# A feed-forward in another order: turn, Wo product and V2 product moved within a batch's cycle

## The chip, the cores and the metric

The kernel runs on one core of a Trainium2 chip. Its time is the device time of one execution in microseconds (us), and the median of several is compared. Engines are TensorE (PE), VectorE (DVE), ScalarE (ACT), GpSimd (POOL) and SyncE (SP), which issues DMAs. L960 is line 960 of the kernel before; lines of the changed kernel stand some lines lower or higher.

## The reference

One gated block on x of 8 batches x 512 tokens x 256: cross attention with 16 heads on a second input, and then a feed-forward of low rank. The part that matters here is what follows attention:

```python
x = x + tanh(g_xattn) * (attn_out @ Wo.T + bo)
n = layernorm(x)                            # over the 256
P = n @ U1                                  # 256 -> 64
H = gelu(P @ V1 + b1)                       # 64 -> 1024, tanh form
x = x + tanh(g_ffn) * ((H @ U2) @ V2 + b2)  # 1024 -> 64 -> 256
```

## The kernel before

It has three stages: projections of queries, keys and values (to about 103 us), attention (to about 553), and the feed-forward (to the end), a loop over the eight batches, in the order `POST`. Nothing schedules the work but its written order: each engine has its own program, a list of instructions in order, and waits on semaphores. An instruction that waits holds back all behind it on its engine. Only the third stage is changed.

For batch i the third stage does this. The names are those of the helpers in the code.

- SP loads the attention output (`load_values`, L383, into `n_in`) and x (`load_tokens`, L389, into `x3`), two batches ahead. POOL adds the bias row to x (`bias_tokens`, L530).
- `split_values`: ACT writes the high part of the attention output (L730, `n_h`), DVE the low part (L907, `n_l`), so that products can be taken in three passes of a fast format (`three`, L971).
- PE `project_out`: 24 matmuls with Wo into PSUM banks 0 and 1 (L971, `wo_h`, `wo_l`).
- DVE `residual` (L920): x1 = gate * product + x, into `x1`, two batches kept. Then `statistics` (L762, L766), POOL's `reciprocal_root` (L452, L454), DVE's `roots` (L772) and `normalise` (L779, into `xn3`).
- PE `turn_normalised`: eight transposes into banks 2 and 3 (L1115). ACT copies their high part (`narrow`, `xnT_h`, L568), DVE takes the low part (`narrow`, `xnT_l`, L757).
- PE `rank`: six matmuls with U1 into bank 6 (L971, `u_h`, `u_l` in the profile). ACT copies them to `pT`, DVE subtracts the low part (`narrow_rank`).
- PE `up`: V1 in eight tiles f of 128 rows, two matmuls each (L1124), into five banks in turn; ACT takes gelu of each (L746, `hT`). PE `down_pair`: U2 on two tiles (L1130), four pairs, adding up in bank 7. ACT copies bank 7 to `rT` (semaphore `down_copied`).
- PE multiplies `rT` with V2 into banks 0 and 1 (L1159). DVE writes the result `y_out` = gate * product + x1 (L960), after POOL has added the bias row to x1 (`bias_result`, L553, on the kept batch, after `normalise`). SP stores it (L436).

The raw weights V1 and U1 arrive in `y_out` before the loop and are split there. Banks 0 and 1 serve both the Wo product and V2, so each waits until DVE has read the other's result. In one pass of PE's loop over i the order is: five V1 tiles, down pair, two V1 tiles, down pair, one V1 tile, two down pairs, the turn of batch i+1, V2 of batch i, the U1 product of batch i+1, the Wo product of batch i+2.

Of the kernel before, what the change touches and what calls it, by code (L numbers as in the profile page):

```python
# [12 lines left out]
P = 128  # L13
# [38 lines left out]
RING = 8  # L52
STORED = 16
# [9 lines left out]
def flamingo_kernel(nc, x, ctx_t, mask, g_xattn, g_ffn, rel_bias, bias_t, Wq, bq, Wk, bk, Wv, bv, Wo, bo,  # L63
                    U1, V1, b1, U2, V2, b2, out, qk_parts, m_rows, values):

    with ExitStack() as ctx:
# [37 lines left out]
        with ExitStack() as phase:  # L104
            x1 = sb("x1", [P, 2, TT, D], stack=phase)
            n_h = sb("n_h", [P, J, S], F32R, stack=phase)
            n_l = sb("n_l", [P, J, S], F32R, stack=phase)
            xn3 = sb("xn3", [P, TT, D], stack=phase)
            xnT_h = sb("xnT_h", [P, J, S], F32R, stack=phase)
            xnT_l = sb("xnT_l", [P, J, S], F32R, stack=phase)  # L110
            pT = sb("pT", [P, S], F32R, stack=phase)
            rT = sb("rT", [P, S], stack=phase)
            x3 = sb("x3", [P, 2, TT, D], stack=phase)
            y_out = sb("y_out", [P, 2, TT, D], stack=phase)
            n_in = sb("n_in", [P, 2, J, S], stack=phase)
            sb("between", [P, S], stack=phase)
            hT = sb("hT", [P, FJ, S], stack=phase)

# [122 lines left out]
        y_stored = [sem(f"y_stored{u}") for u in range(2)]  # L241
# [49 lines left out]
        def _(sp):  # L291
# [99 lines left out]
            v1_raw = y_out[:, 0].rearrange("p t d -> p (t d)")  # L391
            u1_raw = y_out[:, 1, 0, :].rearrange("p (j r) -> p j r", j=J)

# [34 lines left out]
            for i in range(B):  # L428
                if i + 2 < B:
                    if i == 2:  # L430
                        sp.wait_ge(o_stored[1], STORED * (STEPS // 2))
# [5 lines left out]
            for u in range(2):  # L437
                sp.wait_ge(y_stored[u], 32 * (B // 2))

        @block.gpsimd  # L440
        def _(pool):
# [107 lines left out]
            def bias_result(i):  # L549
                u = i % 2  # L550
                pool.wait_ge(xn3_done, i + 1)
                row = row_b[:, 1:2, :].broadcast_to([P, TT, D])
                nc.gpsimd.tensor_tensor(x1[:, u], x1[:, u], row, ALU.add).then_inc(x1_biased, 1)  # L553

            reciprocal_root(0, moments3, var_eps3, root3_done)
            bias_result(0)
            for i in range(B):
                if i + 1 < B:
                    reciprocal_root(i + 1, moments3, var_eps3, root3_done)
                if i + 2 < B:  # L560
                    bias_tokens(i + 2)
                if i + 1 < B:
                    bias_result(i + 1)

        @block.scalar
        def _(act):
# [141 lines left out]
            for n in range(UNITS):  # L708
# [7 lines left out]
                if n == UNITS - 3:  # L716
                    act.wait_ge(ranks_in, 64)
                    act.wait_ge(consts_in, 16 * N_CONSTS)
                    copy(u1_h[:, :, :], y_out[:, 1, 0, :].rearrange("p (j r) -> p j r", j=J))
                    copy(v1_h[:, :], y_out[:, 0].rearrange("p t d -> p (t d)")).then_inc(ffn_high, 1)  # L720
# [12 lines left out]
            def narrow(i):  # L733
                for j in range(J):
                    act.wait_ge(xn3_turned, J * i + j + 1)
                    copy(xnT_h[:, j, :], ps[:, 2 + j, :]).then_inc(xnT_high, 1)
                act.wait_ge(rank_done, i + 1)
# [16 lines left out]
        @block.vector  # L754
        def _(dve):
# [155 lines left out]
            def ffn_weights():  # L911
                dve.wait_ge(ffn_high, 1)
                less(u1_l[:, :, :], y_out[:, 1, 0, :].rearrange("p (j r) -> p j r", j=J), u1_h[:, :, :])
                less(v1_l[:, :], y_out[:, 0].rearrange("p t d -> p (t d)"), v1_h[:, :])

            def residual(i):
# [3 lines left out]
                nc.vector.scalar_tensor_tensor(out=x1[:, u].rearrange("p t d -> p (t d)"), in0=ps[:, 0:2, :].rearrange("p k s -> p (k s)"),  # L920
# [19 lines left out]
            normalise(0, xn3, x1[:, 0], xn3_done)  # L940
            narrow(0)
            narrow_rank(0)
            for i in range(B):
                u, more = i % 2, i + 1 < B
                if more:
                    residual(i + 1)
                    statistics(i + 1, x1[:, 1 - u], x1_done, i + 2, half_stats3, moments3)
                    roots(i + 1, root3_done, rstd3)
                    dve.wait_ge(xn3_turned, J * (i + 1))
                    normalise(i + 1, xn3, x1[:, 1 - u], xn3_done)  # L950
                if i + 2 < B:
                    split_values(i + 2)
                if more:
                    narrow(i + 1)
                dve.wait_ge(x1_biased, i + 1)
                if i >= 2:
                    dve.wait_ge(y_stored[u], 32 * (i // 2))
                for k in range(2):
                    dve.wait_ge(ffn_done, 2 * i + k + 1)
                    nc.vector.scalar_tensor_tensor(out=y_out[:, u, 2 * k:2 * k + 2], in0=ps[:, k, :].rearrange("p (t d) -> p t d", t=2),  # L960
                                                   scalar=gates[:, 1:2], in1=x1[:, u, 2 * k:2 * k + 2],
                                                   op0=ALU.mult, op1=ALU.add).then_inc(y_done, 1)
                if more:
                    narrow_rank(i + 1)

        @block.tensor
        def _(pe):
# [172 lines left out]
            for i in range(B):  # L1140
# [57 lines left out]
```

## Time and profile before

| | us |
|---|---|
| median of 3 runs | 714.99 (713.96 to 715.45) |
| profiled execution, its own time | 711.58 |
| its span, first to last instruction | 709.8 |
| of the span: first V1 product of batch 0 | at 577.13 |
| PE busy / DVE busy / ACT busy / POOL busy | 610.2 / 536.9 / 513.5 / 218.4 |
| mean granted clock of TensorE | 0.949 |

In the profile a row of the timeline gives start, duration, engine, line, operation, and what was written from what; `x8` merges eight of one kind. A bracket gives the idle time of the engine just before the row and what ended it. PE is the matmuls, PEld the loading of weights ahead of them. Names in the profile leave out digits at their end (`x` stands for x1 and x3, `u_h` for u1_h, `ps` is PSUM). A cycle of the feed-forward is cut at the first V1 product of a batch; the cycles 1 to 5 begin at 592.5, 609.8, 627.3, 646.3 and 663.9.

### The profile page before, as it was taken

To read this page: it belongs to the slowest core of one execution; us is meant where nothing else is said; L and a number is where in the kernel's file an instruction comes from. 1 tells how busy PE (TensorE), PEld (TensorE's weight loads), DVE (VectorE), ACT (ScalarE), POOL (GpSimd) and SP (SyncE) were. 2 spreads that over 40 slices of the span, in tenths; PEclk is the share of its full clock that TensorE was granted. 3 is DMA by queue.
4 is the path that set the end of the run, shared out by engine and by line. 5 is a ranking of instruction groups with operands and counts; after the bars stand their busy time and mean duration, and the time that the engine had idled before them with its cause. 6 is when DMAs were issued, how large, how long until landed. Compare 5 with 4: busy or idle time off the path is not lost.

```text
span 709.8 us, 12582 instructions
## 1 busy us (share of the span) xinstructions
PE 610.2 (86%) x4188; PEld 293.3 (41%) x4188; DVE 536.9 (76%) x1450; ACT 513.5 (72%) x601; POOL 218.4 (31%) x292
## 2 busy tenths in 40 slices
PE   8869974699998899899899899899988489888896
PEld 7658851233333333333233333333332346555563
DVE  4736657578998898998989989989971467776752
ACT  4647740479999899898998999899899255444443
POOL 5441112032441441441341341342302145332320
PEclk9989985579999999999999999999999799999999
DMA  6668993677797797797787788778624302233301
GB/s 207 215 221 288 359 363 125 162 167 193 188 238 192 174 222 187 176 223 189 175 211 194 182 203 204 183 186 215 145 75 128 132 2 90 89 90 89 90 30 59
DMA packets 80498, 121.73 MB, mean 172 GB/s; under 512 B 21545, under 2 KB 35241, under 8 KB 80434
## 3 DMA queue, kind: packets, MB, share of 16 engines
q10 hardware_dynamic: 34464, 61.49, 34.4%
q1 hardware_dynamic: 45842, 59.41, 29.1%
q8 instruction: 33, 0.54, 0.3%
q14 instruction: 31, 0.25, 0.1%
q0 software_dynamic: 128, 0.03, 0.0%
HBM read 78.39 MB, written 29.88 MB: 153 GB/s over the span
## 4 chain that ended last, share of the span: by engine, by line
PE 29%; DVE 19%; issue 17%; ACT 16%; DMA 8%; POOL 4%; ACTq 4%; SPq 2%; DVEq 0%; POOLq 0%
ACT p_sb L694 10%; PE ps L971 9%; PE ps L1074 6%; PE ps L1038 5%; ACT ps L568 4%; ACTq L686 3%; DVE t_sb L850 3%; PE ps L1049 3%; PE ps L1061 2%; DVE n_l L907 2%; DVE xn L779 2%; DMA c_in<-in_ctx_dram 2%; DVE mx L850 2%; DMA q_st<-m_rows_dram 2%; DVE stats L762 2%
## 5 line engine op out<-in xcount | busy, mean ns | idle before, releaser
L850 DVE CUSTOM_DVE_ANT_0 t_sb<-ps,bias_q 128x512 f32<-128x512 f32 x512 | 329.5, 686 | 51.0 <-PE ps L1038 29.3
L694 ACT ACTIVATE p_sb<-ps 128x1024 f32<-128x1024 f32 x256 | 251.5, 1021 | 43.2 <-PE ps L1061 29.0
L1038 PE MATMUL ps<-k_st,q_st 49*128 49x512 f32 x512 | 133.2, 518 | 35.8 <-DVE mx L850 20.6
L568 ACT ACTIVATE ps<-seed_t 128x1024 f32<-128x1024 f32 x128 | 131.8, 1030 | 26.4 <-DVE mx L850 21.4
L1074 PE MATMUL ps<-p_sb,v_all 128*17 128x512 f32 x1024 | 136.4, 605 | 0.7 <-ACT p_sb L694 0.7
L1061 PE MATMUL ps<-q_st,k_st 51*128 51x512 f32 x512 | 109.7, 449 | 21.6 <-ACT ps L568 19.9
L1038 PEld LDWEIGHTS ps<-k_st,q_st 49*128 49x128 f32 x512 | 50.1, 193 | 128.6 <-DVE mx L850 99.7
L1049 PE MATMUL ps<-turn,ident 96*32 96x512 bf16 x1024 | 81.2, 389 | 0.0
L1061 PEld LDWEIGHTS ps<-q_st,k_st 51*128 51x128 f32 x512 | 49.2, 189 | 72.5 <-ACT ps L568 67.3
L489 POOL TENSOR_TENSOR o_turned<-o_turned,o_recip 128x256 f32<-128x256 f32 x32 | 19.9, 623 | 151.9 <-DVE o_recip L868 151.9
L1049 PEld LDWEIGHTS ps<-turn,ident 96*32 96x32 bf16 x1024 | 29.5, 98 | 81.5 <-issue 54.1
L746 ACT ACTIVATE hT<-ps,b_col 128x512 f32<-128x512 f32 x64 | 39.3, 689 | 22.4 <-PE ps L1124 22.4
L483 POOL CAST m_parts<-mx 128x16 fp32r<-128x16 f32 x32 | 6.3, 198 | 120.2 <-DVE mx L850 120.2
L850 DVE DVE_READ_ACCUMULATOR2_ANT mx<- 128x1 f32 x512 | 42.7, 83 | 0.0
L452 POOL TENSOR_TENSOR rstd<-mv,eps_pow 128x4 f32<-128x4 f32 x16 | 3.6, 224 | 116.1 <-DVE mv L766 116.1
L462 POOL CAST parts_t<-raw_t 128x512 bf16<-128x512 f32 x32 | 18.7, 614 | 66.0 <-DMA turn<-parts_t 36.4
L864 DVE STREAM_TRANSPOSE o_turned<-ps 128x512 f32<-128x512 f32 x32 | 22.8, 712 | 19.2 <-PE ps L1074 19.2
L475 POOL TENSOR_TENSOR parts_t<-raw_t,parts_t 128x512 bf16<-128x512 f32 x32 | 36.6, 1166 | 0.0
L1130 PE MATMUL ps<-hT,u_sb 128*64 128x512 f32 x128 | 33.4, 614 | 1.2 <-ACT hT L746 1.0
L1074 PEld LDWEIGHTS ps<-p_sb,v_all 128*17 128x17 f32 x1024 | 17.1, 95 | 35.0 <-issue 23.5
L772 DVE SCALAR_TENSOR_TENSOR shift<-mv,rstd 128x4 f32<-128x4 f32 x16 | 8.5, 532 | 28.8 <-POOL rstd L454 28.8
L1124 PE MATMUL ps<-pT,v_h 128*128 128x512 f32 x64 | 27.1, 424 | 2.8 <-DVE pT L757 2.8
(109 smaller groups left out, 894.6 us busy)
## 6 DMA issues: line engine op xcount, KB each, us to landing
bias_q<-xattn_relative_bias_dram ACTq DMA_DIRECT2D x56, 256.0 KB, 5.2
turn<-parts_t ACTq DMA_DIRECT2D x60, 192.0 KB, 3.7
qk_parts_dram<-even_parts SPq DMA_DIRECT2D x8, 1024.0 KB, 6.4
q_st<-qk_parts_dram SPq DMA_DIRECT2D x64, 128.0 KB, 4.1
values_dram<-o_sb SPq DMA_DIRECT2D x32, 256.0 KB, 3.8
seed_t<-in_bias_turned_dram ACTq DMA_DIRECT2D x30, 256.0 KB, 3.6
k_st<-qk_parts_dram ACTq DMA_DIRECT2D x58, 128.0 KB, 4.1
raw_t<-in_bias_turned_dram ACTq DMA_DIRECT2D x28, 256.0 KB, 4.9
```

The costliest lines, as they stand in the source:

```text
L475: nc.gpsimd.tensor_tensor(parts_t[:, 2, t], raw_t[:, t], parts_t[:, 1, t], ALU.subtract).then_inc(part_done, 1)
L568: return nc.scalar.activation(dst, src, ACT.Identity)
L694: nc.scalar.activation(p_sb[:, n % RING], ps[:, bank:bank + 2, :], ACT.Exp).then_inc(exp_done, 1)
L746: nc.scalar.activation(hT[:, f, :], ps[:, FF_BANKS[f % len(FF_BANKS)], :], ACT.Gelu_apprx_tanh, bias=b1_col[:, f:f + 1]).then_inc(gelu_don ...
L850: nc.vector.tensor_tensor_reduce(out=t_sb[:, s, :], in0=ps[:, score_bank(j), :], in1=bias_q[:, h % 2, qt, :], scale=1.0, scalar=LOWEST, op ...
L971: ins = nc.tensor.matmul(dst, a, b, start=(n == 0), stop=(n == len(terms) - 1))
L1038: nc.tensor.matmul(ps[:, score_bank(2 * i + s), :], q_st[at:at + ROWS_S, u, pair, qt * P:(qt + 1) * P], k_st[at:at + ROWS_S, u, pair, :], ...
L1049: nc.tensor.matmul(ps[VW * c:VW * (c + 1), T_BANK + s, :], ident_3[:, :], turn[:, h % 2, c, kt * S:(kt + 1) * S], start=True, stop=False)
L1061: ins = nc.tensor.matmul(ps[:, T_BANK + 2 * (n % 2) + s, :], k_st[at:at + ROWS_T, u, pair, kt * P:(kt + 1) * P], q_st[at:at + ROWS_T, u, p ...
L1074: ins = nc.tensor.matmul(ps[VW * g:VW * g + VC, O_BANK, :], v_all[:, h, TT * b + kt, :], p_sb[:, ORDER.index((kt, pair)), s, :], start=(k ...
L1124: ins = nc.tensor.matmul(ps[:, FF_BANKS[f % len(FF_BANKS)], :], v1[:, f * P:(f + 1) * P], pT[:, :], start=(n == 0), stop=(n == 1))
L1130: ins = nc.tensor.matmul(ps[RANK * k:RANK * (k + 1), 7, :], u2_sb[:, f + k, :], hT[:, f + k, :], start=(f == 0), stop=(f == FJ - 2))
```

## The change

It changes the order in the loop and the buffers that this order needs.

- PE: the turn of batch i+1 comes before the last down pair of batch i; then the last down pair, the Wo product of batch i+2, the U1 product of batch i+1, and V2 of batch i last.
- DVE: in a pass now come the statistics of batch i+1 (its residual was taken in the pass before), the low part of batch i+2's attention output between the statistics and the root, the normalising and the low part of the turned tile, then the residual of batch i+2, `narrow_rank` and the result of batch i.
- ACT: the high part of the turned tile comes before the copy to `rT`; the split of the attention output moves from the middle of the gelus to behind the copy of the U1 product.
- POOL: both bias rows are added after the normalising, x's and then the kept batch's.
- `x1` keeps three batches (`KEPT`); the result is written over the kept batch, `y_out` goes, and the raw weights get a tile of their own (`ranks_raw`). The residual waits until the store of three batches earlier has landed.
- SP: the loads of batch i+2 stand ahead of the stores of batch i−1.

```diff
-            x1 = sb("x1", [P, 2, TT, D], stack=phase)
+            x1 = sb("x1", [P, KEPT, TT, D], stack=phase)
...
+            ranks_raw = sb("ranks_raw", [P, FF + S], stack=phase)
...
-            y_out = sb("y_out", [P, 2, TT, D], stack=phase)
...
@@ SP
-            for i in range(B):
+            for i in range(B + 1):
                 if i + 2 < B:
...
                     load_values(i + 2)
                     load_tokens(i + 2)
-                for k in range(2):
-                    sp.wait_ge(y_done, 2 * i + k + 1)
-                    sp.dma_start(out_v[POST[i], :, 2 * k:2 * k + 2], y_out[:, i % 2, 2 * k:2 * k + 2]).then_inc(y_stored[i % 2], 16)
+                if i:
+                    for k in range(2):
+                        sp.wait_ge(y_done, 2 * i - 1 + k)
+                        sp.dma_start(out_v[POST[i - 1], :, 2 * k:2 * k + 2], x1[:, (i - 1) % KEPT, 2 * k:2 * k + 2]).then_inc(y_stored[(i - 1) % KEPT], 16)
@@ POOL
-            bias_result(0)
-            for i in range(B):
-                if i + 1 < B:
-                    reciprocal_root(i + 1, moments3, var_eps3, root3_done)
-                if i + 2 < B:
-                    bias_tokens(i + 2)
-                if i + 1 < B:
-                    bias_result(i + 1)
+            for i in range(B):
+                if i:
+                    reciprocal_root(i, moments3, var_eps3, root3_done)
                 pool.wait_ge(xn3_done, i + 1)
+                if i and i + 1 < B:
+                    bias_tokens(i + 1)
+                bias_result(i)
@@ ACT
             split_values(0)
             split_values(1)
             narrow(0)
+            narrow_rank(0)
+            split_values(2)
+            act.wait_ge(consts_in, 16 * N_CONSTS)
             for i in range(B):
                 for f in range(FJ):
...
-                    if f == FJ // 2 and i + 2 < B:
-                        split_values(i + 2)
+                if i + 1 < B:
+                    narrow(i + 1)
                 act.wait_ge(down_done, i + 1)
                 copy(rT[:, :], ps[:, 7, :]).then_inc(down_copied, 1)
                 if i + 1 < B:
-                    narrow(i + 1)
+                    narrow_rank(i + 1)
+                if i + 3 < B:
+                    split_values(i + 3)
@@ DVE, residual
+                if i >= KEPT:
+                    dve.wait_ge(y_stored[i % KEPT], 32 * (i // KEPT))
@@ DVE, loop
+            residual(1)
             narrow(0)
             narrow_rank(0)
             for i in range(B):
-                u, more = i % 2, i + 1 < B
-                if more:
-                    residual(i + 1)
-                    statistics(i + 1, x1[:, 1 - u], x1_done, i + 2, half_stats3, moments3)
+                if i + 1 < B:
+                    statistics(i + 1, x1[:, (i + 1) % KEPT], x1_done, i + 2, half_stats3, moments3)
+                    if i + 2 < B:
+                        split_values(i + 2)
                     roots(i + 1, root3_done, rstd3)
                     dve.wait_ge(xn3_turned, J * (i + 1))
-                    normalise(i + 1, xn3, x1[:, 1 - u], xn3_done)
-                if i + 2 < B:
-                    split_values(i + 2)
-                if more:
+                    normalise(i + 1, xn3, x1[:, (i + 1) % KEPT], xn3_done)
                     narrow(i + 1)
+                    if i + 2 < B:
+                        residual(i + 2)
+                    narrow_rank(i + 1)
                 dve.wait_ge(x1_biased, i + 1)
-                if i >= 2:
-                    dve.wait_ge(y_stored[u], 32 * (i // 2))
...
-                if more:
-                    narrow_rank(i + 1)
@@ PE
                 for f in range(0, FJ, 2):
+                    if f == FJ - 2 and more:
+                        turn_normalised(i + 1)
                     ins = down_pair(i, f)
...
                 ins.then_inc(down_done, 1)
+                if i + 2 < B:
+                    if i:
+                        pe.wait_ge(y_done, 2 * i)
+                    project_out(i + 2)
                 if more:
-                    turn_normalised(i + 1)
-                    pe.wait_ge(x1_done, i + 2)
-                else:
+                    rank(i + 1)
+                if i + 2 < B:
+                    pe.wait_ge(x1_done, i + 3)
+                pe.wait_ge(down_copied, i + 1)
+                if i + 2 >= B:
                     pe.wait_ge(y_done, 2 * i)
-                pe.wait_ge(down_copied, i + 1)
                 for t in range(TT):
...
-                if more:
-                    rank(i + 1)
-                if i + 2 < B:
-                    pe.wait_ge(y_done, 2 * (i + 1))
-                    project_out(i + 2)
```

PE before, from the last V1 tile of batch 1 to the next Wo product: the third and fourth down pair (`u2_sb`), the turn (`ident`), V2, the U1 product, Wo.

```order
L1124 MATMUL ps<-pT,v1_h 128x512
...
L1130 MATMUL ps<-hT,u2_sb 64x512 [waits gelu_done]
...
L1130 MATMUL ps<-hT,u2_sb 64x512 [waits gelu_done]
L1130 MATMUL ps<-hT,u2_sb 64x512
L1115 MATMUL ps<-ident,xn3 128x128 [waits xnT_low,xn3_done]
L1115 MATMUL ps<-ident,xn3 128x128 x7
L1159 MATMUL ps<-v2_sb,rT 128x256 [waits down_copied,x1_done]
L1159 MATMUL ps<-v2_sb,rT 128x256 x3
L971 MATMUL ps<-xnT_h,u1_h 128x512 [waits xnT_low]
...
L971 MATMUL ps<-wo_h,n_h 128x256 [waits x1_done,n_low,y_done]
```

Here V2 stands right behind the turn, and the U1 product behind V2.

The same place of PE in the change, from the last V1 tile of batch 1 to the first of batch 2:

```order
L1128 MATMUL ps<-pT,v1_h 128x512
...
L1134 MATMUL ps<-hT,u2_sb 64x512 [waits gelu_done]
L1134 MATMUL ps<-hT,u2_sb 64x512
L1119 MATMUL ps<-ident,xn3 128x128 [waits xnT_low,xn3_done]
L1119 MATMUL ps<-ident,xn3 128x128 x7
L1134 MATMUL ps<-hT,u2_sb 64x512 [waits gelu_done]
L1134 MATMUL ps<-hT,u2_sb 64x512
L975 MATMUL ps<-wo_h,n_h 128x256 [waits x1_done,n_low,y_done]
...
L975 MATMUL ps<-xnT_h,u1_h 128x512 [waits xnT_low]
...
L1170 MATMUL ps<-v2_sb,rT 128x256 [waits down_copied,x1_done]
L1170 MATMUL ps<-v2_sb,rT 128x256 x3
L1128 MATMUL ps<-pT,v1_h 128x512 [waits rank_low]
```

The turn stands between the two last down pairs, and 24 Wo matmuls and the U1 product stand between the last down pair and V2, which waits for the residual of a later batch.

DVE before, one pass (batch 1): the residual of batch 2 to the low part of its U1 product.

```order
L920 SCALAR_TENSOR_TENSOR x<-ps,gates,x 128x1024 [waits x_biased,proj_done]
L762 BN_STATS stats<-x 128x6 [waits x1_done]
...
L766 BN_AGGR mv<-stats 128x2 [waits half_stats3]
...
L772 SCALAR_TENSOR_TENSOR shift<-mv,rstd 128x4 [waits root3_done]
L779 TENSOR_SCALAR xn<-x,rstd,shift 128x256 [waits rstd3,xn3_turned]
...
L907 SCALAR_TENSOR_TENSOR n_l<-n_in,bv_col,n_h 128x512 [waits n_high]
L907 SCALAR_TENSOR_TENSOR n_l<-n_in,bv_col,n_h 128x512
L757 TENSOR_TENSOR xnT_l<-ps,xnT_h 128x512 [waits xnT_high] x2
L960 SCALAR_TENSOR_TENSOR y_out<-ps,gates,x 128x512 [waits ffn_done,x1_biased]
L960 SCALAR_TENSOR_TENSOR y_out<-ps,gates,x 128x512 [waits ffn_done]
L757 TENSOR_TENSOR pT<-ps,pT 64x512 [waits rank_high]
```

Here the residual is first in the pass, and the result stands ahead of the low part of the U1 product.

DVE in the change, the pass of batch 1:

```order
L767 BN_STATS stats<-x 128x6 [waits x1_done]
...
L771 BN_AGGR mv<-stats 128x2 [waits half_stats3]
...
L912 SCALAR_TENSOR_TENSOR n_l<-n_in,bv_col,n_h 128x512 [waits n_high]
L912 SCALAR_TENSOR_TENSOR n_l<-n_in,bv_col,n_h 128x512
L777 SCALAR_TENSOR_TENSOR shift<-mv,rstd 128x4 [waits root3_done]
L784 TENSOR_SCALAR xn<-x,rstd,shift 128x256 [waits rstd3,xn3_turned]
...
L762 TENSOR_TENSOR xnT_l<-ps,xnT_h 128x512 [waits xnT_high] x2
L927 SCALAR_TENSOR_TENSOR x<-ps,gates,x 128x1024 [waits y_stored0,x_biased,proj_done]
L762 TENSOR_TENSOR pT<-ps,pT 64x512 [waits rank_high]
L967 SCALAR_TENSOR_TENSOR x<-ps,gates,x 128x512 [waits ffn_done,x1_biased]
L967 SCALAR_TENSOR_TENSOR x<-ps,gates,x 128x512 [waits ffn_done]
```

The split of the attention output (`n_l`) stands between the statistics and the root instead of behind the normalising; the residual, first in the pass before, stands now behind the low part of the turned tile, for a batch later; the result (L967) is last and is written over the kept batch.

## Rows read from the trace of the kernel before

**Rows 1.** Stretch, length, busy (count) of PE, PEld, DVE, ACT, POOL; clock, DMA share, GB/s.

```profile
592.50:681.50 89.00, 78.81 (x393) 50.29 (x392) 66.56 (x105) 41.84 (x70) 32.08 (x20) 0.98 0.30 88
641.00:646.30 5.30, 5.30 (x29) 4.93 (x29) 1.44 (x3) 0.60 (x1) 0.00 (x0) 0.68 0.54 175
681.50:695.30 13.80, 12.40 (x56) 6.75 (x54) 7.91 (x19) 7.22 (x12) 3.59 (x3) 1.00 0.11 39
```

**Rows 2.** The chain that ended last, cycles 2 and 4: start, us, what.

```profile
610.02 1.30 DVE x L920
...
613.23 0.21 POOL rstd L452
...
614.84 3.50 DVE xn L779 x4
...
621.69 1.29 DVE xnT_l L757 x2
...
623.02 4.48 PE ps L971 x30
...
653.53 1.38 DVE xn L779 x4
```

**Rows 3.** Waits of cycles 1 to 5: waiter <- releaser, us, times, longest.

```profile
PE ps L971 <- DVE xnT_l L757: 8.3, 5, 1.8
```

**Rows 4.** Timeline of DVE and POOL: start, us, engine, line, operation.

```profile
7.45 0.66 DVE L757 TENSOR_TENSOR wT_l<-bias_q,wT_h 128x512 fp32r<-128x512 f32 x1
...
7.62 0.55 POOL L452 TENSOR_TENSOR rstd<-mv,eps_pow 128x4 f32<-128x4 f32 x1 [2.43 <-DVE mv L766]
...
585.40 1.41 DVE L907 SCALAR_TENSOR_TENSOR n_l<-n_in,bv_col,n_h 128x512 fp32r<-128x512 f32 x2
...
585.57 3.48 POOL L553 TENSOR_TENSOR x<-x,row_b 128x1024 f32<-128x1024 f32 x1 [1.59 <-DVE xn L779]
...
588.07 1.40 DVE L960 SCALAR_TENSOR_TENSOR y_out<-ps,gates,x 128x512 f32<-128x512 f32 x2
...
597.33 2.37 POOL L530 TENSOR_TENSOR x<-x,row_b 128x1024 f32<-128x1024 f32 x1
...
597.54 3.28 DVE L779 TENSOR_SCALAR xn<-x,rstd,shift 128x256 f32<-128x256 f32 x4
```

**Rows 5.** The chain, Wo of cycle 0, then cycle 6: start, us, what.

```profile
588.36 4.33 PE ps L971 x30
...
681.63 2.32 PE ps L1124 x10
683.95 1.01 PE ps L1130 x4
684.96 1.13 PE ps L1124 x4
...
687.10 0.66 PE ps L1124 x2
687.76 1.87 PE ps L1130 x8
689.63 1.02 PE ps L1115 x8
690.65 1.73 PE ps L1159 x8
692.39 1.53 PE ps L971 x6
```

**Rows 6.** Timeline of DVE and ACT in cycle 0 and ahead of it.

```profile
572.72 1.29 DVE L757 TENSOR_TENSOR xnT_l<-ps,xnT_h 128x512 fp32r<-128x512 f32 x2 [1.38 <-ACT xnT_h L568]
...
576.37 1.28 ACT L746 ACT_TABLE_LOAD   x1
...
580.76 1.36 ACT L730 ACTIVATE n_h<-n_in,bv_col 128x512 fp32r<-128x512 f32 x2
```

**Rows 7.** DMA issues: tensors, queue, count, KB each, median us to landing.

```profile
out_dram<-y_out SPq DMA_DIRECT2D x16, 256.0 KB, 2.2
```

More of the change, by code:

```diff
@@ L52 @@
 RING = 8
+KEPT = 3
 STORED = 16
@@ L110, in flamingo_kernel @@
             xnT_l = sb("xnT_l", [P, J, S], F32R, stack=phase)
+            x3 = sb("x3", [P, 2, TT, D], stack=phase)
+            ranks_raw = sb("ranks_raw", [P, FF + S], stack=phase)
             pT = sb("pT", [P, S], F32R, stack=phase)
+            n_in = sb("n_in", [P, 2, J, S], stack=phase)
             rT = sb("rT", [P, S], stack=phase)
-            x3 = sb("x3", [P, 2, TT, D], stack=phase)
-            y_out = sb("y_out", [P, 2, TT, D], stack=phase)
-            n_in = sb("n_in", [P, 2, J, S], stack=phase)
-            sb("between", [P, S], stack=phase)
             hT = sb("hT", [P, FJ, S], stack=phase)
+            v1_raw = ranks_raw[:, 0:FF]
+            u1_raw = ranks_raw[:, FF:FF + 2 * J * RANK].rearrange("p (j r) -> p j r", j=J)
         q_st = sb("q_st", [P, STACKS, 2, S], F32R)
@@ L240, in flamingo_kernel @@
         y_done = sem("y_done")
-        y_stored = [sem(f"y_stored{u}") for u in range(2)]
+        y_stored = [sem(f"y_stored{u}") for u in range(KEPT)]
         mask_row = mask.rearrange("b s -> (b s)").rearrange("(a s) -> a s", a=1)
@@ L426, in _ @@
             store_values(STEPS - 1)
-            for i in range(B):
+            for i in range(B + 1):
                 if i + 2 < B:
                     if i == 2:
-                        sp.wait_ge(o_stored[1], STORED * (STEPS // 2))
+                        for u in range(2):
+                            sp.wait_ge(o_stored[u], STORED * (STEPS // 2))
                     load_values(i + 2)
                     load_tokens(i + 2)
-                for k in range(2):
-                    sp.wait_ge(y_done, 2 * i + k + 1)
-                    sp.dma_start(out_v[POST[i], :, 2 * k:2 * k + 2], y_out[:, i % 2, 2 * k:2 * k + 2]).then_inc(y_stored[i % 2], 16)
-            for u in range(2):
-                sp.wait_ge(y_stored[u], 32 * (B // 2))
+                if i:
+                    for k in range(2):
+                        sp.wait_ge(y_done, 2 * i - 1 + k)
+                        sp.dma_start(out_v[POST[i - 1], :, 2 * k:2 * k + 2], x1[:, (i - 1) % KEPT, 2 * k:2 * k + 2]).then_inc(y_stored[(i - 1) % KEPT], 16)
+            for u in range(KEPT):
+                sp.wait_ge(y_stored[u], 32 * len(range(u, B, KEPT)))
         @block.gpsimd
@@ L549, in bias_result @@
             def bias_result(i):
[L550 to L563 removed]
+                row = row_b[:, 1:2, :].broadcast_to([P, TT, D])
+                nc.gpsimd.tensor_tensor(x1[:, i % KEPT], x1[:, i % KEPT], row, ALU.add).then_inc(x1_biased, 1)
+            reciprocal_root(0, moments3, var_eps3, root3_done)
+            for i in range(B):
+                if i:
+                    reciprocal_root(i, moments3, var_eps3, root3_done)
+                pool.wait_ge(xn3_done, i + 1)
+                if i and i + 1 < B:
+                    bias_tokens(i + 1)
+                bias_result(i)
         @block.scalar
@@ L718, in _ @@
                     act.wait_ge(consts_in, 16 * N_CONSTS)
-                    copy(u1_h[:, :, :], y_out[:, 1, 0, :].rearrange("p (j r) -> p j r", j=J))
-                    copy(v1_h[:, :], y_out[:, 0].rearrange("p t d -> p (t d)")).then_inc(ffn_high, 1)
+                    copy(u1_h[:, :, :], u1_raw)
+                    copy(v1_h[:, :], v1_raw).then_inc(ffn_high, 1)
             def split_values(i):
@@ L912, in ffn_weights @@
                 dve.wait_ge(ffn_high, 1)
-                less(u1_l[:, :, :], y_out[:, 1, 0, :].rearrange("p (j r) -> p j r", j=J), u1_h[:, :, :])
-                less(v1_l[:, :], y_out[:, 0].rearrange("p t d -> p (t d)"), v1_h[:, :])
+                less(u1_l[:, :, :], u1_raw, u1_h[:, :, :])
+                less(v1_l[:, :], v1_raw, v1_h[:, :])
             def residual(i):
```

11 lines of the change are left out of this document (5 added, 6 removed).

## The prediction

> **What bounds the kernel now.** I read three views, in this order. First the busy table by stretch, cut where TensorE (PE) begins the V1 products of a batch: the change touches only the stretch after attention, eight cycles of one batch each. Cycle i here is the time from batch i's first V1 product to that of batch i+1. The five middle cycles, 592.5 to 681.5, take 89.0 us, 17.8 each, and PE is busy for 78.81 of them [rows 1]: 10.2 us are idle, 2.0 a cycle, though no other engine is busier. So the order, not the amount of work, sets the cycle, and a better order can win at most the idle part and what the clock lost.
>
> Second, the chain that ended last shows what PE waits for [rows 2]. It runs: the residual (610.02), statistics and root, the normalising of batch i+1 (614.84, 3.50 us), the split of the attention output, the low half of the turned tile (621.69), and only then PE's product with U1 (623.02). All of it is VectorE (DVE) but the root. DVE gets the residual only once the product with Wo has ended; its chain then takes 13.0 us (610.02 to 623.02), and PE has 10.75 us of other work meanwhile (the first eight terms of the sum below). The waits say the same: PE at the line of the U1 and Wo products waited five times for the low half, 8.3 us in all, 1.8 at the longest [rows 3].
>
> Third, two items are slower than by themselves. Normalising takes 1.38 us in one cycle and 3.50 in another [rows 2]; in the timeline the slow ones lie beside GpSimd's (POOL's) bias adds: L530 runs 597.33 to 599.70, L779 starts at 597.54 and needs 3.28 [rows 4].
>
> **The change, part by part.** *PE.* Nothing is added or removed; the turn of batch i+1 moves ahead of the last pair of down products, the Wo product two batches ahead moves ahead of the U1 product, and V2 goes last. I add the cycle from the chain where PE waits for nothing, cycle 6 [rows 5]: first V1 products 2.32; down pair 1.01; V1 1.13; a second pair, also 1.01; V1 0.66; two down pairs 1.87; turn 1.02; V2 1.73; and for U1 with Wo together 4.33 from cycle 0. The sum is 15.08. A down pair that is followed by other work takes 1.01, not the 0.86 that is left of 1.87, so the turn between two pairs adds 0.15: 15.23. V2 now waits for the residual of batch i+2, which starts when Wo's products end and lasts 1.30 [rows 2]; the U1 product, 1.53 [rows 5], covers that with 0.2 to spare for the hand-over, and I add 0.05. New cycle: **15.28**, if PE never waits.
>
> *Does PE wait?* The turn is due 2.32 + 1.01 + 1.13 + 1.01 + 0.66 + 1.01 = 7.14 after the cycle's start. DVE: V2 is last, so the second result of batch i−1 ends about 1.0 into the cycle (some 0.3 for V2's end, 0.70 for the operation, half of the 1.40 of [rows 4]). From the residual's end to the start of normalising is 614.84 − 611.32 = 3.52, and normalising alone 1.38 [rows 2]: done at 5.9, 1.2 early. The residual itself is off that path, being a batch ahead. The split of the attention output, 1.41 for both halves when undisturbed [rows 4], is moved into DVE's wait for the root, so I cost it at nothing; the cover is POOL's root, and if it is gone the 1.2 us take it. The low half of the turned tile is due only after a down pair and the Wo product, so the present wait of 1.8 [rows 3] has nothing left to wait for.
>
> *POOL.* Both bias adds now come after the normalising, so beside DVE's work on PSUM. There they cost nothing: L553 was running at 588.07 when L960, which reads PSUM and one SBUF tile, took its usual 0.70 each [rows 4]. The 3.3 to 3.5 us of normalising become 1.38.
>
> *ACT.* The split's high half leaves the middle of the gelus and stands behind the copy of the rank product; V2 (1.73) and the first V1 product cover its 1.36. Only in cycle 0 not, since the gelu table must be loaded behind it: the split (1.36) and the load (1.28) [rows 6] then stand in series ahead of the first gelu. The bounds are 0 (the first five V1 products hide it and the later gelus catch up) and 1.36; I take the middle, 0.65, since the first down pair needs two gelus and now follows the V1 products at once.
>
> *SP and kept batches.* The result overwrites the kept batch, so the residual of batch i+2 also waits for the store of batch i−1. That store is issued by about 1 us into cycle i. The residual is due at 7.14 + 1.02 + 1.01 + 2.80 (4.33 less 1.53) = 12.0, and the median landing is 2.2 [rows 7]: free. SP's loads are issued ahead of the result's wait in its queue and have a cycle more than they need. In front of cycle 0 the residual of batch 1 (1.30) falls into the 1.38 us that DVE sat idle before the low half [rows 6]: free. The moved tiles cost nothing.
>
> **Sum.** Five middle cycles: 5 × 15.28 = 76.4 in place of 89.0, −12.6. Cycle 0: +0.65. Cycle 6, now 13.8 [rows 1], has no Wo product: 7.14 to the turn, then at most 2.76 from turn to U1 product (689.63 to 692.39, [rows 5]), 1.53 and V2's 1.73: 13.2, −0.6. Cycle 7: unchanged. Together **−12.5 us**. The profiled execution (711.58 us, span 709.8) would become 699.1. The median shown, 714.99, lies 3.4 above that execution; I carry the difference over: **702.5**. As a check: 10.2 us idle [rows 1] plus the clock's fall in one cycle (a granted clock of 0.68 for 5.3 us, so partly 1.2 of 2.4 GHz: 1.7 us) is 11.9.
>
> A rule against the row. In cycle 0 DVE's split (585.40) ran undisturbed, and it was POOL's L553 that stretched to 3.48, where the like L530 took 2.37 [rows 4]; the little L452, 0.21 in the chain [rows 2], took 0.55 at 7.62, beside a DVE operation on two SBUF tiles [rows 4]. So either side may be the one that waits. The Trainium skill (SBUF — State Buffer, "Who interferes with whom") says that a VectorE instruction with two SBUF inputs and a GpSimd instruction that reads SBUF exclude each other, the later one waiting for the whole of the other; by that rule the split in its new place would delay the root, which the trace of before never has side by side. That is the first rival.
>
> **Rivals.**
> *1. The root waits for the split.* DVE's split now starts in the moment in which POOL's two root operations do. Served one after the other, that adds up to 1.41 to normalising: 7.3 for a turn due at 7.14, 0.2 a cycle, six times 1.2. With a late start of the statistics by a few tenths more it is 0.5 a cycle, 3 us: 703.7 to 705.5. For it: the stretched L452. Against it: the slack of 1.2. Chance 0.11.
> *2. The clock falls again.* In one of five cycles PE's granted clock was 0.68 over 5.3 us, after a cycle with the usual idle time [rows 1]: 1.7 us. If the new order has one or two such, 704.2 to 706. Against it: the new cycle hardly idles. Chance 0.09. The other way round, the timed runs stand 3.4 above the profiled one; if that is such falls in the same stretch, they go too: 699. Chance 0.08.
> *3. Slower: the store holds the residual.* V2 on PE now waits for DVE's residual, and that for the store of batch i−1, in cycles 1 to 5. If a store landed later than 11 us after its issue, each us more would go into each of five cycles; from 13.5 us on the gain is gone, at 15 it is 7 us slower, 722. Against it: 2.2 us at the median. Chance 0.03.
> *4. No change.* The idle time comes back at V2, because the residual starts 2 us later than reckoned in every cycle: 715. Against it: DVE has nothing queued ahead of it there but the low half, due 2 us before. Chance 0.03.
>
> **How the numbers follow.** Forecast, −11 to −14: chance 0.66. With rivals 1 and 2 on either side the range of 698.5 to 706 holds about nine tenths by these chances; I keep it, since the hand-over times are an estimate. A change of under 0.2% (1.4 us) is what a measurement of this kernel cannot tell from none. Faster 0.94, same 0.03, slower 0.03.
>
> **What would show it.** Right: cycles 1 to 5 of 15.1 to 15.5 us, PE idle under 0.4 in each; the wait of the U1 product for the low half gone; normalising at 1.4 beside no bias add; cycle 0 some 0.6 longer. Wrong: a wait of the turn for normalising (rival 1), of V2 for the residual over 0.3 us (rivals 3 and 4), a granted clock below 1 after 592 us (rival 2).

## The result, and the profile after

| | before | change |
|---|---|---|
| median of 4 runs, us | 715.22 (713.96 to 716.62) | 703.98 (702.43 to 706.16) |
| profiled execution, us | 711.58 | 702.43 |
| its span | 709.8 | 700.7 |
| first V1 product of batch 0 at | 577.13 | 578.62 |
| from there to the end | 132.67 | 122.08 |

The ratio of the times is 0.9845, with a 95% interval of 0.9812 to 0.9877; the medians differ by 11.2 us, where 12.5 were forecast. The feed-forward, from the first V1 product to the end, differs by 10.6 us between the two traces, and some 1.5 of these are the one fall of the clock in the trace of before. What comes ahead of it, where the change edits little, took 1.5 us longer in the trace of the change.

The same table by stretch as in [rows 1], for cycles 0, 1, 4 and 6 of the change, cut within 0.2 us of the first V1 products:

```profile
578.60:595.20 16.60, 15.73 (x79) 9.94 (x79) 8.29 (x20) 10.14 (x16) 6.73 (x4) 1.00 0.00 0
595.20:610.80 15.60, 15.60 (x80) 9.82 (x78) 9.21 (x22) 8.46 (x15) 6.74 (x4) 1.00 0.39 102
642.00:657.60 15.60, 15.60 (x80) 9.83 (x79) 9.22 (x22) 8.47 (x15) 6.73 (x4) 1.00 0.36 102
673.20:686.40 13.20, 12.64 (x56) 7.06 (x56) 6.44 (x19) 7.24 (x12) 3.59 (x3) 1.00 0.12 41
```

Cycles 1 to 5 are 15.60 us each, forecast 15.28, and PE is busy in all of it: the 2 us of idle time a cycle are gone, and the granted clock is at 1.00, as it is in all eight cycles of this trace. Cycle 0 is 16.4 us by its first products, 1.0 longer than before (forecast +0.65), cycle 6 is 13.2 (forecast 13.2).

The chain that ended last, of the change, from the V1 products of cycle 1 to those of cycle 2:

```profile
595.39 2.34 PE ps L1128 x10
597.73 1.01 PE ps L1134 x4
598.74 1.13 PE ps L1128 x4
599.87 1.01 PE ps L1134 x4
600.88 0.66 PE ps L1128 x2
601.54 1.01 PE ps L1134 x4
602.55 1.02 PE ps L1119 x8
603.57 1.01 PE ps L1134 x4
604.58 4.44 PE ps L975 x30
609.02 1.97 PE ps L1170 x8
610.99 2.33 PE ps L1128 x10
```

It is PE alone now. Against [rows 5] two pieces are longer: the 30 products with Wo and U1, 4.44 in place of 4.33, and V2, 1.97 in place of 1.73. The waits of cycles 1 to 5 of the change, as in [rows 3]:

```profile
DVE shift L777 <- POOL rstd L455: 4.6, 5, 0.9
...
PEld ps L1170 <- DVE x L927: 2.1, 5, 0.4
```

No row names the U1 product and the low half any more. The first row is DVE's wait for the root, now filled in part by the split. The second is new: the load of V2's weights stood still for 0.4 us in each cycle until DVE's residual was done. DVE and POOL of the change in cycle 1, and POOL's root in cycle 6, which has no split:

```profile
597.86 1.38 DVE L912 SCALAR_TENSOR_TENSOR n_l<-n_in,bv_col,n_h 128x512 fp32r<-128x512 f32 x2
...
598.02 0.62 POOL L453 TENSOR_TENSOR rstd<-mv,eps_pow 128x4 f32<-128x4 f32 x1 [8.95 <-DVE mv L771]
...
598.72 1.40 POOL L455 TENSOR_TENSOR rstd<-rstd,eps_pow 128x4 f32<-128x4 f32 x1
...
600.15 0.16 DVE L777 SCALAR_TENSOR_TENSOR shift<-mv,rstd 128x4 f32<-128x4 f32 x1 [0.91 <-POOL rstd L455]
...
600.43 1.38 DVE L784 TENSOR_SCALAR xn<-x,rstd,shift 128x256 f32<-128x256 f32 x4
...
601.89 2.37 POOL L531 TENSOR_TENSOR x<-x,row_b 128x1024 f32<-128x1024 f32 x1 [1.77 <-DVE xn L784]
...
603.80 1.29 DVE L762 TENSOR_TENSOR xnT_l<-ps,xnT_h 128x512 fp32r<-128x512 f32 x2 [2.00 <-ACT xnT_h L566]
...
604.22 2.39 POOL L552 TENSOR_TENSOR x<-x,row_b 128x1024 f32<-128x1024 f32 x1
...
676.03 0.20 POOL L453 TENSOR_TENSOR rstd<-mv,eps_pow 128x4 f32<-128x4 f32 x1 [7.02 <-DVE mv L771]
...
676.31 1.02 POOL L455 TENSOR_TENSOR rstd<-rstd,eps_pow 128x4 f32<-128x4 f32 x1
```

Normalising takes 1.38 with no bias add beside it. The root takes 0.62 and 1.40 beside the split, and 0.20 and 1.02 without it: rival 1's mechanism, 0.80 us in each of cycles 0 to 5. It costs nothing as long as normalising ends before the turn is due. Normalising ends at 601.81, and the turn starts at 602.48: 0.67 us of slack are left, where 1.2 were reckoned without the stretched root.

### The profile page after: what moved, and what is told of

Same layout as the page of the kernel before. It is cut to its first block, busy times and chain, and to the rows that moved or that the text cites. A ratio compares the mean times of both kernels' runs of the same rounds, so it can differ in the third digit from the quotient of the medians.

```text
span 700.7 us, 12589 instructions
## 1 busy us (share of the span) xinstructions
PE 606.4 (87%) x4188; PEld 291.6 (42%) x4188; DVE 513.0 (73%) x1450; ACT 513.6 (73%) x601; POOL 219.6 (31%) x292
## 4 chain that ended last, share of the span: by engine, by line
PE 39%; ACT 18%; issue 15%; DVE 10%; DMA 8%; ACTq 4%; POOL 3%; SPq 2%; DVEq 0%; POOLq 0%
ACT p_sb L692 10%; PE ps L975 10%; PE ps L1078 6%; PE ps L1042 5%; ACT ps L566 5%; PE ps L1128 4%; PE ps L1134 4%; ACTq L684 4%; PE ps L1053 3%; DVE t_sb L855 3%; PE ps L1065 3%; PE ps L1170 2%; DMA c_in<-in_ctx_dram 2%; DMA q_st<-m_rows_dram 2%; DVE mx L855 2%
## 5 line engine op out<-in xcount | busy, mean ns | idle before, releaser
L1042 PE MATMUL ps<-k_st,q_st 49*128 49x512 f32 x512 | 131.6, 512 | 37.7 <-DVE mx L855 21.6
L453 POOL TENSOR_TENSOR rstd<-mv,eps_pow 128x4 f32<-128x4 f32 x16 | 6.1, 379 | 103.8 <-DVE mv L771 103.8
L1078 PEld LDWEIGHTS ps<-p_sb,v_all 128*17 128x17 f32 x1024 | 17.1, 95 | 35.2 <-issue 24.2
L975 PE MATMUL ps<-wo_h,n_h 128*128 128x256 f32 x64 | 20.5, 321 | 8.4 <-DVE n_l L912 8.4
```

The lines of the kernel that those rows point to most:

```text
L975: ins = nc.tensor.matmul(dst, a, b, start=(n == 0), stop=(n == len(terms) - 1))
L1042: nc.tensor.matmul(ps[:, score_bank(2 * i + s), :], q_st[at:at + ROWS_S, u, pair, qt * P:(qt + 1) * P], k_st[at:at + ROWS_S, u, pair, :], ...
L1078: ins = nc.tensor.matmul(ps[VW * g:VW * g + VC, O_BANK, :], v_all[:, h, TT * b + kt, :], p_sb[:, ORDER.index((kt, pair)), s, :], start=(k ...
```

## The experiments

Below, cycles are cut at the first V1 product of each batch in the timeline, and "feed-forward" is from the first to the end of the span. In the two traces of the change these lengths repeat within 0.02 us a cycle, while what comes ahead of them took between 577.1 and 584.7 us in the thirteen traces of this study; so the experiments are read from them, and the timed ratios, each to runs of the kernel before on the same chip, only support them. All other kernels, the one before too, have one trace each.

| run | cycles 0 to 6 | feed-forward | median us, ratio to before |
|---|---|---|---|
| before | 15.39 17.29 17.51 19.01 17.61 17.53 13.84 | 132.67 | 715.22 |
| change | 16.42 15.60 15.60 15.60 15.60 15.60 13.18 | 122.08 | 703.98, 0.9845 |
| before, adds late | 15.22 15.59 16.57 15.08 15.62 15.36 13.85 | 121.81 | 705.81, 0.9823 (0.9757 to 0.9890) |
| change, x's add early | 16.42 17.11 17.15 17.11 17.12 17.14 13.18 | 129.68 | 711.66, 0.9919 (0.9887 to 0.9950) |
| change, V2 in banks 2, 3 | 16.19 15.35 15.35 15.34 15.35 15.35 13.14 | 120.55 | 703.54, 0.9813 (0.9742 to 0.9885) |
| change, gelu table early | 15.51 15.61 15.59 15.60 15.59 15.61 13.18 | 121.15 | 703.57, 0.9785 (0.9715 to 0.9856) |
| before, loads ahead | 15.39 15.60 17.57 15.60 17.56 15.60 13.85 | 125.61 | one run, 708.04 |
| before, adds late, loads ahead | 15.18 15.08 15.08 15.08 15.08 15.08 13.83 | 118.90 | 701.00, 0.9835 (0.9793 to 0.9878) |
| change, both repairs | 15.31 15.35 15.34 15.35 15.35 15.34 13.15 | 119.61 | 701.54, 0.9847 (0.9808 to 0.9885) |
| change again | 16.42 15.59 15.61 15.59 15.61 15.59 13.20 | 122.03 | 701.81, 0.9868 (0.9825 to 0.9911) |
| before, one add late, loads ahead | 15.41 15.64 15.60 15.60 15.59 15.64 13.85 | 121.83 | one run, 708.27 |
| change, root longer | 16.37 15.62 15.57 15.56 15.56 15.55 13.22 | 121.86 | one run, 704.17 |
| change, root longer twice | 16.41 16.56 16.53 16.51 16.56 16.56 13.73 | 127.24 | one run, 711.79 |

Theory A is that of the prediction: the new order on PE and DVE gives DVE's chain more time. Theory B came from comparing the traces: besides the order, the change takes out of that chain two collisions of POOL's adds with DVE, 2.1 us each, and that alone might do. One is in [rows 2]: normalising at 3.50 in place of 1.38, beside x's add. The other, in the same cycle of before, is the low part of the attention output (the split on DVE) beside the kept batch's add, 3.51 in place of the 1.41 of [rows 4]:

```profile
618.25 3.51 DVE L907 SCALAR_TENSOR_TENSOR n_l<-n_in,bv_col,n_h 128x512 fp32r<-128x512 f32 x2
...
618.41 2.80 POOL L553 TENSOR_TENSOR x<-x,row_b 128x1024 f32<-128x1024 f32 x1 [0.55 <-DVE xn L779]
```

### The adds moved, in the old order

```diff
                     reciprocal_root(i + 1, moments3, var_eps3, root3_done)
+                    pool.wait_ge(xnT_low, J * (i + 2))
                 if i + 2 < B:
                     bias_tokens(i + 2)
                 if i + 1 < B:
                     bias_result(i + 1)
```

> The kernel before, with one edit: POOL's two bias adds of a pass wait for the low half of the turned tile, so they no longer run beside DVE's normalising and split; PE, DVE, ACT and SP keep the old order. Theory A (the gain of the change is the new order on PE and DVE): the chain residual, statistics, root, normalising, split, low half still has to fit between the Wo product and the U1 product; cycles stay above 16.5 us, time 709 or more. Theory B (the gain is mostly that the adds no longer hold DVE): the chain loses two waits of 2.1 us each, 13.0 becomes 8.8, PE has 10.75 us of work meanwhile and waits no more; cycles of 15.1 to 15.3 us, time about 702, as fast as the change or faster.

The feed-forward took 121.81 us, as little as the change: the gain does not need the new order, and theory A falls as the account of it. But the cycles are uneven, 15.08 at best and 16.57 at worst. The chain that ended last, of this run from cycle 0 into cycle 1, says what comes next:

```profile
588.63 1.41 DVE y_out L961 x2
...
590.05 0.38 SPq L436
...
590.48 0.58 SPq L383
...
591.10 6.49 DMA n_in<-values_dram
...
597.61 1.33 ACT n_h L731 x2
598.95 1.74 ACT hT L747 x3
...
600.73 1.10 PE ps L1131 x4
```

SP issues the loads of batch i+2 behind the stores of the result, they take 6.5 us, ACT's split waits for them (597.61), and the gelus stand behind the split. In the kernel before, ACT had this wait in three of cycles 1 to 5, behind DVE's longer chain:

```profile
ACT n_h L730 <- DMA n_in<-values_dram: 2.9, 3, 1.5
```

### x's add back beside normalising, in the new order

```diff
-            for i in range(B):
-                if i:
-                    reciprocal_root(i, moments3, var_eps3, root3_done)
-                pool.wait_ge(xn3_done, i + 1)
-                if i and i + 1 < B:
-                    bias_tokens(i + 1)
-                bias_result(i)
+            pool.wait_ge(xn3_done, 1)
+            bias_result(0)
+            for i in range(B - 1):
+                reciprocal_root(i + 1, moments3, var_eps3, root3_done)
+                if i + 2 < B:
+                    bias_tokens(i + 2)
+                pool.wait_ge(xn3_done, i + 2)
+                bias_result(i + 1)
```

> The changed kernel, with POOL's adds where they stood before: x's bias row behind the root and ahead of the normalising, so beside it, and the kept batch's behind it. Theory A: the new order has slack for it, cycles stay at 15.6 to 16.0, time under 707. Theory B: normalising becomes 3.5 us, 2.1 longer, where the trace of the change shows 0.67 us of slack ahead of the turn; PE waits 1.4 us for the turn in each of six cycles (17.0 us), time about 712.

Theory B again: 17.1 us, 1.5 more in each of five cycles; in cycle 0, where normalising ends 2.6 us ahead of the turn in the change (584.29 and 586.88), nothing. DVE and POOL in one cycle of this run, and the waits of cycles 1 to 5:

```profile
604.75 2.33 DVE L778 SCALAR_TENSOR_TENSOR shift<-mv,rstd 128x4 f32<-128x4 f32 x1 [0.91 <-POOL rstd L455]
...
604.70 2.36 POOL L531 TENSOR_TENSOR x<-x,row_b 128x1024 f32<-128x1024 f32 x1
...
607.19 1.38 DVE L785 TENSOR_SCALAR xn<-x,rstd,shift 128x256 f32<-128x256 f32 x4
```

```profile
PE ps L1120 <- DVE xn L785: 7.4, 5, 1.5
```

`shift`, 128 x 4 numbers, takes 2.33 in place of 0.16: POOL's add started 0.05 ahead of it, and both end together (607.06 and 607.08). PE then waits 1.5 for the turn. So the change's order with the old place of that one add keeps 3.0 of its 10.6 us, and half of that is the fall of the clock, which this run does not have. The new order does have a part in the gain: the kept batch's add stands at its old place here too, but the split, now ahead of the root, is out of its way.

### V2 in other banks

```diff
-                    nc.vector.scalar_tensor_tensor(out=kept, in0=ps[:, k, :].rearrange("p (t d) -> p t d", t=2),
+                    nc.vector.scalar_tensor_tensor(out=kept, in0=ps[:, 2 + k, :].rearrange("p (t d) -> p t d", t=2),
...
+                    if i and f in (3, 4):
+                        pe.wait_ge(y_done, 2 * (i - 1) + f - 2)
                     up(i, f)
...
-                    if i:
-                        pe.wait_ge(y_done, 2 * i)
                     project_out(i + 2)
...
-                if i + 2 < B:
-                    pe.wait_ge(x1_done, i + 3)
...
-                if i + 2 >= B:
-                    pe.wait_ge(y_done, 2 * i)
...
-                    ins = nc.tensor.matmul(ps[:, t // 2, (t % 2) * D:(t % 2 + 1) * D],
+                    ins = nc.tensor.matmul(ps[:, 2 + t // 2, (t % 2) * D:(t % 2 + 1) * D],
```

> The changed kernel, with the V2 product in PSUM banks 2 and 3 in place of 0 and 1: V2 waits no longer for the residual of batch i+2, nor the Wo product for the result; instead the fourth and fifth V1 tile wait for the two halves of the result. Theory C (the cycle is 15.60 and not 15.28 because V2 and its weight load stand still until the residual): V2's piece falls from 1.97 to 1.73, cycles of 15.3 to 15.4, 1.5 us less in all. Rival: V2's products take 1.97 by themselves at this place, or the fourth V1 tile waits for the result as long: cycles of 15.6, no change.

Theory C holds: the chain of this run has V2 at 1.73 again, 0.25 less in each of six cycles.

```profile
605.34 4.44 PE ps L975 x30
609.78 1.73 PE ps L1166 x8
```

Wo and U1 stay at 4.44 here, so their 0.11 above [rows 5] is not V2's wait; it belongs to this order. The starts of single products show a step of that size: in the change the first Wo product, which follows a down pair, starts 0.23 ahead of the second (604.51, 604.74), and in the kernel before, where it follows U1, 0.11 (589.72, 589.83). What causes the step was not tried.

### The gelu table early

```diff
             split_values(0)
+            nc.scalar.activation(hT[:, 0, 0:2], gates[:, :], ACT.Gelu_apprx_tanh)
             split_values(1)
```

> The changed kernel, with a gelu of two numbers per partition (into a tile that is not in use) behind ACT's first split, so that the gelu table is loaded while ACT is idle ahead of cycle 0. Theory D (cycle 0 is long because the table load stands behind the moved split): the first gelu starts as the first V1 tile ends, 1.3 us earlier, the first down pair 0.8 earlier; cycle 0 falls from 16.6 to 15.7 or 15.8, 0.8 us less in all. Rival: the later gelus hide it: cycle 0 stays 16.6.

Theory D holds: cycle 0 fell by 0.91, a little more than the 0.8 expected. ACT of the change at the same place shows the three steps in series:

```profile
577.74 1.32 ACT L728 ACTIVATE n_h<-n_in,bv_col 128x512 fp32r<-128x512 f32 x2
579.44 1.28 ACT L749 ACT_TABLE_LOAD   x1 [0.38 <-PE ps L1128]
580.73 4.37 ACT L749 ACTIVATE hT<-ps,b_col 128x512 f32<-128x512 f32 x7
```

The table load also waited 0.38 us for PE's first V1 product, which it did not before ([rows 6]: it began at 576.37, ahead of that product at 577.13). The change adds a second wait (`consts_in`) ahead of the first gelu; in its trace the gelu carries that one, and the wait for PE has become an instruction of its own ahead of the load (L748, at 579.39). That the added wait is the reason was not tried by itself.

### The loads ahead, alone and with the adds late

The edit on SP is the change's, with the old `y_out`:

```diff
-            for i in range(B):
+            for i in range(B + 1):
...
                     load_values(i + 2)
                     load_tokens(i + 2)
-                for k in range(2):
-                    sp.wait_ge(y_done, 2 * i + k + 1)
+                if i:
+                    for k in range(2):
+                        sp.wait_ge(y_done, 2 * i - 1 + k)
...
```

> The kernel before with the change's order on SP alone: the loads of batch i+2 ahead of the stores of batch i-1. In the run with the late adds the split on ACT waited for this load in four of five cycles, with the gelus behind it. Theory B (DVE held by the adds is what sets the cycle; the load is the next bound behind it): cycles stay at 17.3 to 17.6 us, the feed-forward from the first V1 product to the end at 131 to 133 us. Rival (the load sets the cycle already): cycles below 16.5.

Neither came: the cycles alternate between 15.60 and 17.57. DVE's split and POOL's add on the kept batch in cycles 1 and 2 of this run, the two beginning within 0.2 us:

```profile
604.47 1.41 DVE L909 SCALAR_TENSOR_TENSOR n_l<-n_in,bv_col,n_h 128x512 fp32r<-128x512 f32 x2
...
604.63 3.47 POOL L555 TENSOR_TENSOR x<-x,row_b 128x1024 f32<-128x1024 f32 x1 [1.60 <-DVE xn L781]
...
620.06 3.53 DVE L909 SCALAR_TENSOR_TENSOR n_l<-n_in,bv_col,n_h 128x512 fp32r<-128x512 f32 x2
...
620.23 2.80 POOL L555 TENSOR_TENSOR x<-x,row_b 128x1024 f32<-128x1024 f32 x1 [1.59 <-DVE xn L781]
```

In cycle 1 the second half of the split went ahead of POOL, and POOL's add needs 3.47 in place of 2.4; in cycle 2 POOL went between the halves, the split needs 3.53 in place of 1.41, and the cycle is 1.97 longer. The starts do not tell why: the add begins 0.16 us after the split in one and 0.17 in the other. So of the two collisions it is the one between the split and the kept batch's add that takes most, and what it costs depends on which of the two goes first; x's add meets `shift` in both cycles. With this edit and that of the late adds together:

> The kernel before, PE, DVE and ACT in the old order, with POOL's adds behind the low half and SP's loads ahead of the stores. Theory B: with the adds and the load both out of the way PE never waits, and the old order has the shorter cycle, 15.08 by the sum of its pieces: cycles 1 to 5 at 15.1 each, cycle 0 at 15.2, cycle 6 at 13.85, feed-forward 119 us, 3 us less than the change. Rival (the new order on PE is needed to keep PE busy): cycles of 15.6 and more with waits of the U1 product, feed-forward 122 or more.

Here each of cycles 1 to 5 is 15.08, the sum of the pieces of the old order, and the feed-forward is 118.90, 3.2 us under the change. Two cycles of it by stretch:

```profile
597.88:612.96 15.08, 15.08 (x80) 9.76 (x79) 9.24 (x21) 8.32 (x14) 5.98 (x5) 1.00 0.29 99
612.96:628.04 15.08, 15.08 (x80) 9.77 (x79) 9.25 (x21) 8.32 (x14) 5.98 (x5) 1.00 0.35 110
```

And with SP's edit and only the kept batch's add moved:

```diff
                 if i + 2 < B:
                     bias_tokens(i + 2)
                 if i + 1 < B:
+                    pool.wait_ge(xnT_low, J * (i + 2))
                     bias_result(i + 1)
```

> The kernel before with SP's loads ahead and only one of POOL's two adds moved: that of the kept batch (L553 before) behind the low half; x's add stays behind the root, beside normalising. In the run with the loads alone, cycles were 15.6 where DVE's split won the SBUF port from the kept batch's add and 17.57 where it lost. Theory B': the collision of that one add with the split is what costs, 1.97 us a lost cycle; x's add only delays normalising into the work that PE still has. Cycles 1 to 5 all at 15.6, the split at 1.41 in each, feed-forward 121.5 to 122. Rival (both adds cost alike): cycles of 16.3 and more, feed-forward over 125.

The narrower theory holds: 15.6 in each cycle, the split at 1.41, while `shift` takes 2.33 in each. The last 0.5 us a cycle, down to 15.08, is x's add, which makes the turn 0.45 late.

### Both repairs of the change, and the change again

The first has the two diffs of V2's banks and of the gelu table in one kernel, the second no edit.

> The changed kernel with both repairs, V2 in banks 2 and 3 and the gelu table early. If the two terms are independent: cycle 0 at 15.2 to 15.3, cycles 1 to 5 at 15.35, cycle 6 at 13.15, feed-forward 119.5 to 119.8, 2.4 us less than the change and level with the old order with late adds and early loads.

> The changed kernel once more, as the measure for the others on the same chip. Feed-forward 122.1 us from the first V1 product to the end, cycles of 15.60 as in its first trace; the first V1 product between 577 and 584, since the traces so far show that much in the stages ahead of it, which nothing here edits.

The two terms add up, to 119.61, and the change repeats at 122.03. In the timed runs on this chip the medians are 701.00 for the old order with late adds and early loads, 701.54 and 701.81 for these two. The intervals overlap, so by time the three are not told apart; by their traces they are.

### How much the root may be stretched

The edit, in the changed kernel; the second run does it twice in a row:

```diff
                 if i:
+                    pool.wait_ge(moments3, i + 1)
+                    nc.gpsimd.tensor_tensor(spare[:, i - 1, :], eps_pow[:, 0, :], eps_pow[:, 1, :], ALU.pow)
                     reciprocal_root(i, moments3, var_eps3, root3_done)
```

> The changed kernel with one more power of 128 x 4 numbers on POOL (1.02 us, into a tile that nobody reads) ahead of each root from cycle 0 on. The trace of the change shows the root stretched by 0.80 beside the split, and 0.67 us between the end of normalising and the turn. If that slack is what hides rival 1: the root ends 1.0 to 1.1 later, the turn waits 0.35 to 0.45, cycles of 15.95 to 16.05. If there is other slack behind it: 15.60 as before; if none was left: 16.6.

The forecast of 15.95 to 16.05 missed. Cycles stayed at 15.6, since the extra operation took the wait for the split on itself (1.43) and the root behind it ran undisturbed, 0.60 later in all. That leaves the question open, so the second:

> The changed kernel with two more powers on POOL ahead of each root. One more power moved the root's end by only 0.60 us, from 2.17 to 2.77 after the statistics, as the extra operation took the wait for the split on itself; cycles stayed at 15.6, with about 0.1 us left ahead of the turn. The second power stands alone and must cost its whole 1.02 and a hand-over: the root ends 1.6 to 1.7 later than in the change, the turn waits 0.9 to 1.0, cycles 1 to 5 of 16.5 to 16.6, feed-forward 127 to 128 us. If cycles stay at 15.6, the slack ahead of the turn is not what hides the stretched root.

16.5 us a cycle, and PE waits for the turn, 0.9 at each:

```profile
PE ps L1123 <- DVE xn L788: 4.5, 5, 0.9
```

So the 0.67 us in front of the turn is all that hides the stretched root; a root that ends 1.6 us later than the change's comes through with what is over.

## Why the prediction came out as it did

- **The time** fell inside the range, 1.5 us above the forecast, and its sum was 1.9 us too large in the feed-forward (−12.5 forecast, −10.6 in the traces). That the median came so near is in part luck: the profiled execution, forecast at 699.1, took 702.43, and the 3.4 us carried over from it to the median turned out to be 1.6.
- **The term of the five middle cycles** was mis-sized: 15.28 forecast, 15.60 measured, 1.6 us in all. The step that failed is "I add 0.05" for V2's wait on the residual. The U1 product does cover the residual, but not the load of V2's weights that follows: V2's piece grew by 0.24. The other 0.11 is in Wo and U1, at the new place of Wo behind a down pair.
- **Cycle 0**: +0.65 forecast, +1.03 measured. The series of split and table load was right, and 0.65 was the middle between its bounds; the load's own wait for PE, 0.38, and V2's wait were missing. By the two repairs the table load with its waits was worth 0.91 and V2's wait 0.23.
- **Cycle 6** (−0.6) was right at −0.66, cycle 7 unchanged at −0.01.
- **The clock**: before, one cycle had the fall to 0.68 ([rows 1], 19.01 us); no cycle of the change has one. But the other traces have none in cycles 0 to 6 either, not even where PE idles for 1.5 us (change, x's add early) or 2.3 us (before, loads ahead) in a cycle. So the fall, some 1.5 us, is that of one execution of the kernel before; that the new order prevents it is not shown.
- **What bounds the kernel**: here the argument failed, although the number did not: the sum adds up PE's pieces, and does not ask what it was that freed PE. "So the order, not the amount of work, sets the cycle" gave the gain to the new order on PE, and treated normalising's 3.50 us as something the new order removes on the side. The runs show the reverse. With POOL's x add at its old place the new order keeps 3.0 of 10.6 us; with the adds and the loads moved and PE's order left alone, the old order needs 15.08 a cycle and beats the new one. The chain in [rows 2] held the evidence: 13.0 us with two waits of 2.1 in it, against 10.75 of other work. Taking 4.2 from 13.0 would have shown that the old order has time enough, up to the late loads. A warning stood in cycle 4, whose 1.38 us for normalising the prediction quotes: the cycle was no shorter (17.61 us), since x's add held `shift` there instead (L772 at 651.09, 2.34 us).
- **"There they cost nothing"**, for POOL's adds beside DVE's work on PSUM, was right: in the change L762, which reads PSUM and one SBUF tile, kept its 1.29 with L552 beside it.
- **Rival 1** came true in its mechanism, at 0.80 us a cycle and not the 1.41 of one after the other, and not in its price, as the slack held. The Trainium skill (SBUF — State Buffer, "Who interferes with whom") says that a VectorE instruction with two SBUF inputs and a GpSimd instruction that reads SBUF exclude each other. The traces agree for `shift` and add, which end 0.02 us apart (607.08 and 607.06), and within 0.2 us for split and add. For root and split they do not wholly agree: the root ended 0.88 us after the split (600.12 and 599.24), where it takes 1.30 by itself, so a part of it ran beside the split.
- **Rivals 3 and 4** did not come as told: V2's weight load waited 0.4 us a cycle for the residual, of which 0.24 reached PE, and the residual's own wait ended with PE's Wo products, not with a store.
- **Its own signs** were not all met: cycles of 15.60 lie outside "15.1 to 15.5", and the 0.4 us at V2's weights is over the 0.3 that it had named as a sign of being wrong.

## What to carry to other kernels

Where an engine off the path works on SBUF beside a chain of VectorE, price the chain without the collisions before a reorder is credited: one wait on POOL's queue and one loop on SP's did more here (a feed-forward of 118.90 us) than the whole change (122.08), which moves both as well. Behind the first bound look for the second, such as a load that is late only once the chain is short. And a matmul group whose first weight load must wait can pay for that load as well (V2: 1.97 us in place of 1.73), so such a group is better given a PSUM bank that has long been free.

## What the runs showed of the hardware that was not expected

- Which goes first, GpSimd's add or the second half of VectorE's split, can alternate: 15.60, 17.57, 15.60, 17.56, 15.60 us in one trace, with the same instructions and nearly the same starts in each cycle.
- What comes ahead of the first V1 product, which the edits hardly touch, took 577.1 to 584.7 us in thirteen traces, a spread larger than most of the differences studied.
- With a second wait added ahead of the first gelu, the gelu's wait for PE stands ahead of the table load: 0.38 us.
- V2's eight passes took 1.97 us where the first weight load had to wait, and 1.73 where it had not.
